# Nine expert slots in four scan steps, fewer halved products, adds one step sooner and tile chains moved, in a scan and mixture-of-experts kernel

## What was changed

In the second half of the tokens, GpSimd's products are halved only for odd groups (eight of the sixteen no longer are). Nine expert slots stand beside four scan steps, where there were eight, so that 65 of the 131 slots lie before the end of the scans (58 before). During the scans the up matmuls of a step stand directly behind the drive, ahead of the sums, and the gelus ahead of the chain's copies. Each expert is added one step sooner (`ADD_LAG`). The steps of the tiles' chains are moved. In SyncE's order two broadcast loads of C stand ahead of C's stores and reloads, and three loads of up weights and the second half's full C store follow the spreads of B.

```diff
--- before.py
+++ after.py
@@ -101,7 +101,7 @@
 STATE_RING = 3
 TERM_RING = 3
 C_RING = 4
-HALVED = [POOL_MADE[i] and i >= HSTEPS // 2 for i in range(STEPS)]
+HALVED = [POOL_MADE[i] and (i >= HSTEPS // 2 if h == 0 else g % 2 > 0) for i, (h, g, _) in enumerate(ORDER)]
 C_COPIES = 16
 SUM_PLANES = 2
@@ -139,7 +139,7 @@
 DOWN_LAG = 3
 SLOTS_ALL = TILES * UNITS + DOWN_LAG
-LATE_UNITS = HTILES * UNITS
+LATE_UNITS = HTILES * UNITS + KT
 LAST_SLOTS = [(q + 1) * KT - 1 + DOWN_LAG for q in range(TILES * EXPERTS)]
@@ -568,31 +568,32 @@
                 load_up(2 * n)
                 load_up(2 * n + 1)
                 widen_c(7 + n)
-            store_c_full(1)
+            load_up(4)
+            widen_c(9)
             store_c(1)
             sp.dma_start(b_down[:, :], b_down_in).then_inc(ffn_loaded, 16)
-            load_up(4)
-            load_up(5)
-            widen_c(9)
+            widen_c(10)
             load_c(1)
-            widen_c(10)
-            load_up(6)
-            load_up(7)
             widen_c(11)
             sp.wait_ge(b_rep_ready, 4)
             sp.wait_ge(drive_shown, last_use(0, 0) + 1)
             for m in range(PAIRS):
                 spread(1, 0, m)
-                if m % 2 == 1:
-                    widen_c(12 + m // 2)
+                if m % 4 == 3:
+                    widen_c(12 + m // 4)
+            load_up(5)
+            load_up(6)
+            load_up(7)
+            store_c_full(1)
+            widen_c(14)
             sp.wait_ge(u_turned, CHUNKS)
             for e in range(EXPERTS):
                 load_down(e)
-                if e >= 3 and e % 2 == 1:
-                    widen_c(16 + e // 2 - 1)
+                if e % 2 == 1:
+                    widen_c(15 + e // 2)
             sp.wait_ge(drive_shown, last_use(0, 1) + 1)
             widen_c(19)
@@ -953,6 +954,9 @@
                                      bias=out_less[:, j:j + 1]).then_inc(out_scaled, 1)
             for i in range(LAST):
+                if i < STEPS:
+                    for s in slots_at(i):
+                        gelu(s)
                 for j in range(TILES):
                     if i == Z2_AT[j] and j > 0:
                         turn_z2(j)
@@ -964,9 +968,10 @@
                         turn_weights(j)
                     if i == BIAS_AT[j]:
                         start_acc(j)
-                for s in slots_at(i):
-                    if s < TILES * UNITS:
-                        gelu(s)
+                if i >= STEPS:
+                    for s in slots_at(i):
+                        if s < TILES * UNITS:
+                            gelu(s)
         @block.tensor
         def _(pe):
@@ -1208,6 +1213,9 @@
             for i in range(1, LAST):
                 if i + 1 < STEPS:
                     show_drive(i + 1)
+                if i < STEPS:
+                    for s in slots_at(i):
+                        up(s)
                 if i == ATTEND_AT[0] + 1:
                     attend(0, ATTEND_FIRST, PLANES[0] + 1)
                 if 0 <= i - SUM_LAG < STEPS and BY_PE[i - SUM_LAG]:
@@ -1245,9 +1253,10 @@
                     if i == BIAS_AT[j]:
                         show_bias(j)
-                for s in slots_at(i):
-                    if s < TILES * UNITS:
-                        up(s)
+                if i >= STEPS:
+                    for s in slots_at(i):
+                        if s < TILES * UNITS:
+                            up(s)
                 for s in slots_at(i):
                     if s in LAST_SLOTS:
                         for k in range(KT):
@@ -1553,29 +1562,29 @@
 CB_REST_AT, SOFT_POS_AT = 5, 3
 CB_LO_AT, B_SLOTS_AT, STEP_SIZES_AT, U_REST_AT, U_LO_AT = 7, (7, 9, 11), 3, 11, 13
-ATTEND_AT = (31, 41, 55, 67)
+ATTEND_AT = (31, 41, 53, 67)
 ATTEND_FIRST = 1
-STATS_AT = (32, 43, 57, 70)
-POOL_ATTN_AT = (30, 43, 57, 68)
-MID_AT = (33, 44, 59, 72)
-POOL_MID_AT = (32, 44, 59, 71)
-ENTER_AT = (34, 45, 61, 74)
-Z2_AT = (34, 46, 62, 77)
-GATE_AT = (35, 47, 63, 79)
-LOGITS_AT = (36, 49, 65, 78)
-POOL_GATE_AT = (35, 49, 65, 83)
-WEIGHTS_AT = (38, 51, 67, 81)
-COMBINE_AT = (39, 52, 68, 84)
-BIAS_AT = (39, 53, 69, 89)
+STATS_AT = (32, 43, 55, 69)
+POOL_ATTN_AT = (30, 43, 55, 67)
+MID_AT = (33, 44, 57, 71)
+POOL_MID_AT = (32, 44, 57, 70)
+ENTER_AT = (34, 45, 59, 73)
+Z2_AT = (34, 46, 60, 75)
+GATE_AT = (35, 47, 61, 76)
+LOGITS_AT = (35, 48, 63, 76)
+POOL_GATE_AT = (35, 48, 63, 79)
+WEIGHTS_AT = (37, 50, 64, 79)
+COMBINE_AT = (39, 50, 65, 80)
+BIAS_AT = (39, 51, 66, 82)
 POOL_FOLD_AT = 49
 FOLD_AT = 66
 SLOTS_FROM = 35
-SLOTS_BESIDE, SLOTS_ALONE = 8, 2
-
-ADD_LAG = 2
+SLOTS_BESIDE, SLOTS_ALONE = 9, 2
+
+ADD_LAG = 1
 def first_slot(i):
```

## The program it belongs to

```python
x = x + _layernorm(_L0_attn_ref(_layernorm(x), ...))      # x: (8, 512, 128)
x = x + _layernorm(_L0_ffn_ref(_layernorm(x), ...))

def _L0_attn_ref(x, norm_w, x_proj_w, dt_proj_w, dt_proj_b, A_log, D, out_proj_w):
    xn = _rmsnorm(x, norm_w)
    proj = jnp.einsum('bld,pd->blp', xn, x_proj_w)
    delta_lo, Bs, Cs = jnp.split(proj, [DT_RANK, DT_RANK + STATE], axis=-1)    # 8, 64, 64
    delta = jax.nn.softplus(jnp.einsum('blr,dr->bld', delta_lo, dt_proj_w) + dt_proj_b)
    A = -jnp.exp(A_log)
    # in chunks of 64 tokens, from a state of zero each:
    def step(h, inp):
        dt, bt, ct, xt = inp
        h = jnp.exp(dt[..., None] * A) * h + dt[..., None] * bt[:, None, :] * xt[..., None]
        return (h, jnp.einsum('mdn,mn->md', h, ct))
    ...
    return jnp.einsum('bld,od->blo', y + x * D, out_proj_w)

def _L0_ffn_ref(x, w_gate, W1, b1, W2, b2):               # 8 experts, hidden 512, top 2
    gate = jax.nn.softmax(flat_x @ w_gate.T, axis=-1)
    ...
    h = jax.nn.gelu(jnp.einsum('td,edh->teh', flat_x, W1) + b1, approximate=False)
    y = jnp.einsum('teh,ehd->ted', h, W2) + b2
    out = jnp.einsum('ted,te->td', y, cw)                 # cw: the two chosen scores, else 0
```

## Where the time went without the edit

| quantity | before |
|---|---|
| time, median of 3 runs | 186.53 us (185.94 to 188.0) |
| profiled execution | 185.47 us, span 183.6 us (core 5, the slowest) |
| spans of the cores | 177.4 (core 7) to 183.6 us (core 5) |
| mean granted TensorE clock | 0.932 (core 0) to 0.969 (core 6); core 7 0.966, core 5 0.954 |
| busy on core 5: PE, DVE, ACT, POOL | 159.3, 134.8, 111.0, 105.9 us |
| halving on POOL (L707) | 24 of 0.725 us |
| PE busy in 102 to 110 and 110 to 122 us | 6.79 of 8, 9.77 of 12 us |
| granted clock in 90 to 94 us | core 5 0.50, core 7 1.00 |

### Its profile

The page is one execution under the profiler, slowest core; times in us unless marked ns, Lnnn a source line. Parts: engine busy times, 40 slices in busy tenths (PEclk is TensorE's granted clock), DMA queues, the critical chain, the costliest instruction groups (busy, mean ns, idle before and its releaser), DMA issues.

```text
span 183.6 us, 3718 instructions; the slowest of 8 cores (177.4 to 183.6 us)
## 1 busy us (share of the span) xinstructions
PE 159.3 (87%) x1249; PEld 133.5 (73%) x1249; DVE 134.8 (73%) x267; ACT 111.0 (60%) x286; POOL 105.9 (58%) x117
## 2 busy tenths in 40 slices
PE   5679789999929989893999979699989999999990
PEld 1335578889828867572798858579978999999990
DVE  5577699999866989999346879989999744332123
ACT  7189997999993999731231332234533567758540
POOL 8820247877246765649763869999999903212001
PEclk9999999999997999997557999999999999999999
DMA  5117643588678699850320112112100000000000
GB/s 91 33 27 156 139 92 94 163 238 220 182 157 238 166 252 245 196 142 3 88 79 8 57 59 61 57 57 67 50 14 2 0 4 16 4 0 0 14 4 14
DMA packets 20522, 16.01 MB, mean 87 GB/s; under 512 B 9224, under 2 KB 15000, under 8 KB 20504
## 3 DMA queue, kind: packets, MB, share of 16 engines
q1 hardware_dynamic: 20504, 15.78, 34.2%
HBM read 13.35 MB, written 1.51 MB: 81 GB/s over the span
## 4 chain that ended last, share of the span: by engine, by line
PE 38%; SPq 18%; issue 11%; DVE 11%; POOL 7%; ACT 6%; DMA 6%; POOLq 0%; DVEq 0%; ACTq 0%
PE y_bank L1168 9%; PE h_bank L1152 9%; SPq L539 6%; DVE state L1374 6%; PE c_rows L1088 3%; SPq L533 3%; POOL term L701 3%; ACT decay L836 3%; SPq L512 3%; PE drive L1047 3%; SPq L504 2%; DMA c_parts_dram<-cb_part 2%; DMA c_wide<-c_full_dram 2%; PE drive L1168 2%; SPq L521 2%
## 5 line engine op out<-in xcount | busy, mean ns | idle before, releaser
L1374 DVE TENSOR_TENSOR_SCAN state<-decay,drive 128x512 f32<-128x512 f32 x64 | 76.2, 1208 | 12.9 <-PE drive L1047 8.5
L701 POOL TENSOR_TENSOR term<-state,c_wide 128x512 f32<-128x512 f32 x32 | 40.7, 1273 | 35.4 <-DVE state L1374 29.7
L875 ACT ACTIVATE hidden<-h_bank,late 128x128 f32<-128x128 f32 x96 | 30.3, 364 | 44.1 <-PE h_bank L1152 43.9
L836 ACT ACTIVATE decay<-delta,a_neg 128x252 f32<-128x252 f32 (+1 forms) x88 | 45.1, 596 | 0.0
L1152 PE MATMUL h_bank<-z2T,w_up 128*128 128x128 f32 x192 | 32.5, 294 | 0.2 <-ACT hidden L875 0.2
L1168 PE MATMUL y_bank<-w_down,hidden 128*128 128x128 f32 x192 | 27.4, 289 | 3.0 <-DVE ffn_acc L1449 2.5
L1152 PEld LDWEIGHTS h_bank<-z2T,w_up 128*128 128x128 f32 x192 | 26.6, 200 | 2.8 <-issue 1.8
L1047 PE MATMUL drive<-b_spread,u_rows 128*128 128x128 bf16 x256 | 26.1, 227 | 2.3 <-DVE state L1374 1.7
L1168 PEld LDWEIGHTS y_bank<-w_down,hidden 128*128 128x128 f32 x192 | 25.0, 204 | 3.6 <-issue 2.0
L1047 PEld LDWEIGHTS drive<-b_spread,u_rows 128*128 128x128 bf16 x256 | 19.1, 102 | 7.3 <-issue 3.9
L1088 PE MATMUL h_bank<-term,early 128*128 128x128 f32 x112 | 17.3, 297 | 4.3 <-POOL term L707 3.3
(11 more groups left out here) (184 smaller groups left out, 209.1 us busy)
## 6 DMA issues: line engine op xcount, KB each, us to landing
c_wide<-c_full_dram SPq DMA_DIRECT2D x32, 256.0 KB, 3.7
w_up<-in_W SPq DMA_DIRECT2D x8, 256.0 KB
w_down<-in_W SPq DMA_DIRECT2D x8, 256.0 KB
c_full_dram<-hidden SPq DMA_DIRECT2D x4, 256.0 KB, 5.8
b_spread<-b_rep SPq DMA_DIRECT2D x24, 32.0 KB, 2.7
x_in<-in_x SPq DMA_DIRECT2D x2, 128.0 KB, 3.0
out<-z_tok SPq DMA_DIRECT2D x4, 64.0 KB, 1.6
c_parts_dram<-cb_part SPq DMA_DIRECT2D x2, 96.0 KB, 5.4
```

The source lines that it names most:

```text
L701: made = nc.gpsimd.tensor_tensor(term_of(i), state[:, i % STATE_RING, :].rearrange("p (n t) -> p n t", t=CHUNK), c_wide[:, p % C_RING, :, ...
L836: nc.scalar.activation(decay[:, slots, :, n, 1:CHUNK], steps.rearrange("p (h w t) -> p h w t", w=HCHUNKS, t=CHUNK)[:, :, :, 1:CHUNK], ACT. ...
L875: nc.scalar.activation(hidden[:, unit % HIDDEN_RING, :], up_bank(unit)[:, 0:P], ACT.Gelu, bias=b_up[:, e, k:k + 1]).then_inc(hidden_ready, 1)
L1374: nc.vector.tensor_tensor_scan(state[:, i % STATE_RING, :], decay[:, decay_slot(h, g), w, :, :].rearrange("p n t -> p (n t)"), drive[i % 2 ...
```

## A guess before measuring

It took waits for GpSimd's C rows and products as the early limits and TensorE as the bound from 122 us. Terms -3 - 2.5 - 1 + 3.6 gave 183.6 us; 2.5 us for the clock gave 181.2, range 176.8 to 185.8.

## Measured

Run time went up by 1.8%.

The changed kernel took 189.32 us (median of 4 runs, 188.25 to 191.01) against 186.44 us: a ratio of 1.0184, 95% interval 1.0114 to 1.0254. Run again later, on another chip, it took 187.73 us against 185.72 us: 1.0125, interval 1.004 to 1.0209. It is slower, by 1.3 to 1.8%, where 181.2 us was forecast. The profiled execution spans 181.0 (core 0) to 187.5 us (core 6).

What follows compares the result with a forecast made beforehand.

Steps and rivals of the forecast that it cites:

- the stretch at 82 us: TensorE stands 1.83 us for GpSimd's product; sooner logits, that product unhalved and expert slots ahead of the sum win 2.5 us.
- the reordered loads: Around 48 us GpSimd waits up to 4.7 us for a C row; two widened-C loads moved ahead win 3 us.
- The other half of that step: At 82 us logits one step sooner and a product no longer halved (0.72 us of GpSimd), within the 2.5 us.
- the far case: Dips stay or move, reordered loads bring back as much waiting, 3.6 us of extra matmuls stand alone: 189 us.
- Unhalved products: Eight products give TensorE two more matmuls each, about 8 x 0.45 = 3.6 us added; GpSimd's 5.8 us saved mostly off the path.
- The clock: Half clock in seven cores after the 82 us stall may be missing or short: even chances, worth 5 us, 2.5 on average.

## Looking back

### Why the prediction was wrong

The forecast was 181.2 us; the kernel took 189.32 us and, run again, 187.73 us (the old kernel 186.44 and 185.72 us). The step that failed is the one on the stretch at 82 us, which was to win 2.5 us by putting expert slots ahead of the sums: that placement cost 1.9 to 2.8 us instead. Beside it, the reordered loads stood in the sum as 3 us won, and their price, 3.7 us at the seam of the two halves of the tokens (from the 31st to the 37th of the 64 scans), did not stand in it.

**The main cause: the first up matmul was put ahead of the first tile's gate.** The forecast said that the up matmuls of the experts, put ahead of the scans' sums, give TensorE work while it waits for a product, and that this and the gate's logits one step sooner save 2.5 us. In the first step with expert slots the opposite holds. The up matmul waits for all sixteen weight loads. TensorE's program has the matmul that makes a scan's C rows and the gate matmul behind it, and both start only after it; VectorE, whose gate piece now comes before its next scan, stands too. The chain of waits of the changed kernel, core 2 (start, length, what):

```profile
72.16 9.87 DMA w_down<-in_W
82.03 0.04 issue
82.07 0.71 PE h_bank L1157 x4
82.78 0.32 PE c_rows L1069
83.10 0.33 PE misc L1125 x2
83.43 0.02 issue
83.45 0.19 DVE gate_top L1431
...
84.48 0.05 DVE state L1383
```

From the issue of the last down weight to the landing of the last weight it took 9.87 us; the ups came at 82.07 us, the gate at 83.10, and the scan at 84.48. The Trainium skill (TensorE: Matmul & The Clock Gate, "Step-by-step: what each phase is for") says that weight loads may be pulled ahead but matmuls stay in program order; this trace agrees, the ready gate matmul starting only after the late up. With only this step's ups and gelus put back behind the chain, the kernel took 185.85 us beside 187.73 us for the whole change, and its median core reached the 37th scan at 81.7 instead of 84.3 us and the end at 181.3 instead of 184.1 us. That one placement costs 1.9 us of the kernel's time and 2.8 us of the median core's in the two profiles (2.3 us over all executions), by itself enough to make the change slower rather than level. Part of the price is there without any late load: with the old order of loads put back, all weights landed in time, the gate matmul still came 1.1 us after the end of z2T, its input, and with the first ups behind it 0.2 us. VectorE's own wait for the gate accounts for 1.6 to 2.0 us of the 2.8 (medians 1.9 and 2.3 against 0.3 us); the rest was not traced to one wait. It takes both moves to hold VectorE so, the ups ahead of the gate matmul and VectorE's gate piece ahead of its 37th scan; the second was not put back alone.

The other half of that step came true. GpSimd's product of the 37th scan starts 0.2 us after its scan's end where it started 2.9 us after it, and that of the 39th 0.1 us where it was 2.5 us (medians). With the new order of loads alone in the old kernel both stay at 2.9 and 2.5 us, so the moved tables did it. But this was traded for VectorE's 1.9 to 2.3 us at the gate, ahead of the 37th scan itself. With the first ups behind the gate both waits are short, 0.3 us each.

**Loads: the gain was seen, its price was not.** The forecast counted 3 us from C rows (the broadcast loads of C that GpSimd multiplies by) loaded sooner. That part came: the 25th scan started 2.2 us sooner. But three up-weight loads and the C stores, taken out of the early stretch, were put in front of later C rows and of the down weights. That was named only as part of the far case. With the new order alone in the old kernel the 25th scan came 2.7 us sooner, the 31st to 37th took 3.7 us more, of which 2.6 us were regained by the 43rd, and the time was 185.99 us against 185.89. The row that matters most is that of the 31st scan. It was issued at 61.2 us and landed after 3.5 us in the old kernel; in the changed one it was issued at 64.7 and landed after 7.0 us, and GpSimd's product came 3.8 us after the scan instead of 0.1 us. With the new order alone in the old kernel it was 3.9 us late, with the old order in the changed kernel 0.1 us (all medians of the eight cores). Not every landing grew: the C rows issued on core 2 from 60 to 82 us, first changed, then before:

```profile
L533 SPq DMA_DIRECT2D c_wide<-c_full_dram x7: 544/921/2767, 60.7 to 79.3; - x7
...
DMA to landing us min/median/max: 5.1/7.2/9.7
...
L533 SPq DMA_DIRECT2D c_wide<-c_full_dram x7: 522/550/1392, 62.7 to 81.1; - x7
...
DMA to landing us min/median/max: 3.1/7.0/8.0
```

The medians are alike, as later C rows stood among the down weights before too. What changed is the head of the stretch: the C row of the 29th scan now stands right behind three up weights and two stores, that of the 31st behind two down weights more.

The Trainium skill (DMA: Bandwidth & Descriptors, "Queues, rings and completion order") says that each DMA engine consumes the descriptors of one issuer's ring in order. The trace fits that: the C rows of the 29th and the 31st scan, now issued behind bulk loads, took 6.6 and 7.0 us to land instead of 3.7 and 3.5. In the old kernel the late down weights did not hold the gate, as the gate stood ahead of the ups (0.2 us from the end of z2T to the gate matmul on every core).

**Unhalved products: the term held.** 3.6 us of extra matmuls were forecast for eight products, 0.45 us each, with GpSimd's saving off the path. With all products halved again the kernel took 185.92 us (ratio to the old kernel 1.0033 instead of 1.0184 and 1.0125), and from the 43rd scan to the end 83.9 us instead of 86.3 to 86.6. So 2.4 to 2.7 us are the price of the five or six products whose sums fall there, and over the whole span the median core ended 3.3 us sooner. This loss was in the forecast's sum, so it makes the kernel slow but doesn't explain the miss. The other pieces (ninth slot, sooner adds, moved chains) were not run apart.

**The clock: the dip moved and did not go.** An even chance worth 5 us had been given to its absence. Half clock counted as lost time, (1 minus the granted clock) times the length, mean of the eight cores: 0.3 us in 60 to 80 us and 4.1 us in 80 to 100 us before, 2.3 and 1.4 us after. The old dip followed a stall at 82 us; that stretch is better now. But the new waits for C rows bring a dip of their own. With the old order of loads put back in the changed kernel, the two stretches lose 0.2 and 0.9 us; with the new order alone in the old kernel, 1.9 and 2.1 us. The dip from 60 to 80 us thus belongs to the loads. Windows of the slowest core, changed kernel (length; busy PE, PEld, DVE, ACT, POOL; clock):

```profile
core 6: us, PE busy (x) PEld busy (x) DVE busy (x) ACT busy (x) POOL busy (x), PEclk, DMA share, GB/s
...
60.00:78.00 18.00, 12.69 (x78) 10.12 (x78) 10.43 (x13) 14.20 (x31) 6.18 (x7) 0.80 0.97 227
78.00:82.00 4.00, 3.70 (x18) 2.65 (x18) 3.86 (x9) 0.00 (x0) 2.36 (x3) 0.62 1.10 239
```

TensorE had stood for a product from 67 to 71.3 us there, and its matmuls then ran at the lower of the two levels (1.2 GHz) until about 81 us. So 0.7 us less was lost in these 40 us; over the whole span it was 8.4 us before and 6.7 and 7.0 us in the two profiles of the changed kernel. The 2.5 us put into the sum did not come.

**The sum again.** Median cores: -2.2 early, +0.3 behind it, +6.6 at the seam of the two halves, -3.5 where the old dip lay, +3.1 in the scans behind it, -1.9 in the tail, +2.4 us in all; the measured medians differ by 2.9 and 2.0 us. Of the 6.6 us the new order of loads alone makes 3.7 in the old kernel, and 2.3 us stay when the old order is put back in the changed one. Three things were each undone alone in the changed kernel: the placement at the gate (ratio to the old kernel 1.0016), the unhalved products (1.0033) and the order of loads (1.0066, 186.28 us). Each undo took back most or all of the loss, so the three losses stand against gains elsewhere; no two were undone together, and that they add up is not shown. With the ups put back at every step the kernel took 184.18 us, ratio 0.9951 (0.9893 to 1.0009). Against the old kernel on its chip the median core over all executions is 1.3 us quicker with that, and level with one step put back, so the later steps may cost something too; the two were run on different chips and their intervals overlap.

### What to carry to other kernels

Before work is moved ahead in an engine that runs in order, look up everything that its first instance waits for: here a wait for all weights was harmless behind a gate and stopped two engines ahead of it. A load taken out of one crowded stretch of a queue is in front of something in another; follow it to the first consumer there. Where TensorE is the bound, relieving GpSimd with extra matmuls is a loss of nearly their whole length, as it was here. A load's time to land is to be held against the same load of the other kernel: a median over all loads hides how crowded each stretch already was.

### What was unexpected of the hardware

From the issue of the last 256 KB down weight to the landing of the last weight it took 9.87 us, while the DMA engines moved 217 GB/s (core 2, 57 to 74 us). The old kernel moved 214 GB/s in the same stretch: the change took no more bytes through it, but put them in another order. After its wait of 4.34 us TensorE stayed at the lower clock for 10 us, from 70.8 to 81.0 us on core 6, though it was at work again from 71.3 us. Executions of one kernel also differ by core: the first up stood for the down weights for 0.3 to 1.8 us on six cores in one profile of the changed kernel, and in the other for 2.3 us on one core and 0.2 to 0.9 us on four. The landing thus falls just around the moment of use, and the placement decides how much of it is paid.
